# Shared expert of a decoder layer: ten up products in the attention's last steps, the last group behind the experts, one block to the end

### What is the reference?

```python
def reference(x, ctx_512, ...):
    x = x + self_attention(layernorm(x))          # 16 heads, 4 key/value groups, 64 tokens a sequence
    x = x + cross_attention(layernorm(x), ctx_512) @ Wc.T + bc
    return x + ffn(layernorm(x))

def ffn(hidden_states, ...):                      # 4096 tokens of 256; 64 experts of 176; capacity 96
    x = hidden_states.reshape(-1, H)
    scores = jax.nn.softmax(x @ gate_weight.T, axis=-1)
    ...                                           # best 3 of 8 groups of experts, best 6 experts in them
    oh = jax.nn.one_hot(flat, E, dtype=jnp.int32)
    pos = jnp.sum(jnp.cumsum(oh, axis=0) * oh, axis=-1) - 1
    slot = flat * C + jnp.minimum(pos, C - 1)     # what overflows an expert shares its last slot
    buf = jnp.zeros((E * C, H), x.dtype).at[slot].set(x[tok]).reshape(E, C, H)
    g = jnp.einsum('ech,emh->ecm', buf, Wg)
    u = jnp.einsum('ech,emh->ecm', buf, Wu)
    out = jnp.einsum('ecm,ehm->ech', jax.nn.silu(g) * u, Wd).reshape(E * C, H)
    yk = out[slot].reshape(T, K, H)
    y = jnp.sum(yk * topk_w[..., None].astype(yk.dtype), axis=1)
    shared = jax.nn.silu(x @ Sg.T) * (x @ Su.T) @ Sd.T      # 352 wide
    return (y + shared).reshape(B, S, H)
```

### What was edited?

The shared weights are loaded during the attention's last steps, and ten of the up products (all six of group 0, four of group 1) are put in the attention's steps 64 to 72, one a step and two in the last; ScalarE saves the first six. Group 0's gate then works on the saved values. GpSimd takes the last token's bits two groups earlier. Two late pieces, in place of eight, stand ahead of the experts; 18 are spread over all the experts' slots, and the last group's ten stand behind the experts, its four down products behind most of the overflow's share. The final phase is merged into the expert phase, without a barrier: the queue waits for the last additions to the sums, and GpSimd and VectorE go on from their own semaphores. The buffers for the sums lie in the input of the shared expert and in weight buffers, so groups 3 and 7 are loaded last.

```diff
+GE = 5
+MC = [(0, 128), (128, 128), (256, MS - 256)]
+AT = {2 * NT + k: (k,) for k in range(8)} | {2 * NT + 8: (8, 9)}
+SAVED = 6
+SOON = SAVED + 4
...
+                if g == 2 * NG + 1:
+                    sp.wait_ge(s_sc, 4 * (2 * NG - 1))
+                    sp.dma_start(mem["sgu"], w["sgu"].rearrange("(c p) n -> p c n", p=128)).then_inc(s_shw, 16)
+                    sp.dma_start(mem["sd"][:, 0:2, :], w["sd"][0:256].rearrange("(c p) n -> p c n", p=128)).then_inc(s_shw, 16)
+                    sp.dma_start(mem["sd"][0:MS - 256, 2, :], w["sd"][256:MS]).then_inc(s_shw, 16)
...
+            def shared_up(k):
+                i, u = k // 6, k % 6
+                (m0, n), half = MC[u // 2], u % 2
+                if k == 0:
+                    pe.wait_ge(s_shw, 48)
+                    pe.wait_ge(s_sub, 2 * NT)
+                if u == 0:
+                    pe.wait_ge(*saved(("XN1", NG + i)))
+                if k >= 4:
+                    pe.wait_ge(s_shs, k - 3)
+                for c in range(2):
+                    at = half * MS + m0
+                    last = nc.tensor.matmul(mem["banks"][(k + 2) % 4][0:n, :], mem["sgu"][:, c, at:at + n],
+                                            xnT[:, c, TOK * i:TOK * (i + 1)], start=c == 0, stop=c == 1)
+                last.then_inc(s_shu, 1)
...
+                for k in AT.get(m, ()):
+                    shared_up(k)
...
+            def shared_save(k):
+                n, half = MC[k // 2][1], k % 2
+                act.wait_ge(s_shu, k + 1)
+                nc.scalar.copy(mem["su" if half else "sg"][0:n, k // 2, :], mem["banks"][(k + 2) % 4][0:n, :]).then_inc(s_shs, 1)
...
+                for k in AT.get(m - 1, ()):
+                    if k < SAVED:
+                        shared_save(k)
...
+    y0 = xnT[:].rearrange("p c n -> p (c n)").rearrange("p (g t e) -> p g t e", t=GT, e=E)
+    wgu_words = wgu[:].rearrange("p j n -> p (j n)")
+    y1 = [wgu_words[:, GT * E * g:GT * E * (g + 1)] for g in range(5)]
+    y1 += [tk[:, GT * E * g:GT * E * (g + 1)] for g in range(2)]
+    y1 = [y.rearrange("p (t e) -> p t e", e=E) for y in y1] + [sh]
...
-    AHEAD = 8
+    AHEAD = 2
+    BEHIND = len(LATE) - 6 - GT
+    SLOTS = {(NE - 1) * (k - AHEAD) // (BEHIND - AHEAD): k for k in range(AHEAD, BEHIND)}
+    ORDER = [g for g in range(NG) if g % 4 != 3] + [g for g in range(NG) if g % 4 == 3]
+    NO = 2 * (NG - 1)
 
     def at_slot(e):
 
-        k = AHEAD + e // 2
-        return k if e % 2 == 0 and k < len(LATE) else None
-
-    s_in = sem("shared_weights")
+        return SLOTS.get(e)
...
-            sp.dma_start(sgu[:], w["sgu"].rearrange("(c p) n -> p c n", p=128)).then_inc(s_in, 16)
-            sp.dma_start(sd[:, 0:2, :], w["sd"][0:256].rearrange("(c p) n -> p c n", p=128)).then_inc(s_in, 16)
-            sp.dma_start(sd[0:MS - 256, 2, :], w["sd"][256:MS]).then_inc(s_in, 16)
...
+            for h in range(2):
+                sp.dma_start(lastsb[NE * h:NE * (h + 1), :], w["lasts"]).then_inc(s_last, 16)
+            sp.wait_ge(s_gu, NE)
+            sp.wait_ge(s_d, NE)
+            sp.wait_ge(s_over, 1)
+            sp.wait_ge(s_add, GE)
+            for k in range(2):
+                sp.wait_ge(s_s[k], 16 * NE // 2)
+            for g in ORDER:
+                if g == 3:
+                    sp.wait_ge(s_late, BEHIND + 6)
+                sp.dma_start(y0[:, g], sums[0][g]).then_inc(s_y[g], 16)
+                sp.dma_start(y1[g], sums[1][g]).then_inc(s_y[g], 16)
...
             def early_up(g):
                 for u in range(6):
-                    if g >= 1:
-                        pe.wait_ge(s_sil, 6 * (g - 1) + u + 1)
+                    if ups(g, u) <= 0:
+                        continue
+                    if g >= 2:
+                        pe.wait_ge(s_sil, silus(g - 1, u))
...
-            pe.wait_ge(s_in, 48)
-            early_up(0)
...
+            def overflow(b):
+                if b >= 6:
+                    pe.wait_ge(s_xo, b - 5)
+                for t in range(2):
+                    at = 256 * (b % NG) + 128 * t
+                    rows = weight_rows(NG + b // 2)
+                    last = nc.tensor.matmul(P[b % 6][:, E * t:E * (t + 1)], wt[rows, at:at + 128], lastsb[rows, :],
+                                            start=True, stop=True)
+                last.then_inc(s_ov, 1)
+
+            for k in range(BEHIND, BEHIND + 6):
+                late(k)
+            pe.wait_ge(s_last, 32)
+            pe.wait_ge(s_over, 1)
+            pe.wait_ge(s_xe, NE)
+            pe.wait_ge(s_o, NE)
+            for b in range(NO):
+                overflow(b)
+            for k in range(BEHIND + 6, len(LATE)):
+                late(k)
+            for b in range(NO, 2 * NG):
+                overflow(b)
...
+                    if g == 0:
+                        nc.scalar.activation(sg[0:m, c, :], sg[0:m, c, :], ACT.Silu).then_inc(s_sil, 1)
+                        continue
...
+            for k in range(BEHIND, BEHIND + 6):
+                late_silu(k)
+            for i, g in enumerate(ORDER):
+                act.wait_ge(s_res, i + 1)
+                act.dma_start(out_rows[g], X[:, GT * g:GT * (g + 1), :]).then_inc(s_out, 16)
+            act.wait_ge(s_out, 16 * NG)
...
+            last_token()
             nc.gpsimd.iota(tk[:], pattern=[[-UNIT, NT * 64]], base=NT * 128 * UNIT, channel_multiplier=0,
                            allow_small_or_imprecise_dtypes=True).then_inc(s_tk, 1)
             add(0)
             hidden(2)
             add(1)
-            last_token()
...
-            for k in range(2):
-                pool.wait_ge(s_s[k], 16 * NE // 2)
+            for g in ORDER:
+                pool.wait_ge(s_y[g], 32)
+                nc.gpsimd.tensor_tensor(y0[:, g], y0[:, g], y1[g], ALU.add).then_inc(s_sum, 1)
...
-def final_phase(nc, ctx, mem, w):
...
+            dve.wait_ge(s_add, GE)
+            dve.wait_ge(s_ladd, GT * (NG - GE - 1))
+            for k in range(BEHIND, BEHIND + 6):
+                late_drain(k)
+            for b in range(NO):
+                overflow(b)
+            for i, g in enumerate(ORDER):
+                if i == 2:
+                    for k in range(BEHIND + 6, len(LATE)):
+                        late_drain(k)
+                    dve.wait_ge(s_ladd, GT * (NG - GE))
+                    for b in range(NO, 2 * NG):
+                        overflow(b)
+                dve.wait_ge(s_sum, i + 1)
                 dve.wait_ge(s_xo, 2 * g + 2)
-                rows = slice(GT * g, GT * (g + 1))
-                nc.vector.tensor_tensor(X[:, rows, :], X[:, rows, :], y0[:, rows, :], ALU.add).then_inc(s_x, 1)
+                x = X[:, GT * g:GT * (g + 1), :]
+                nc.vector.tensor_tensor(x, x, y0[:, g], ALU.add).then_inc(s_res, 1)
```

More of the change, by code:

```diff
@@ L254, in attention_phase @@
     s_te = sem("experts_step")
+    s_shw = sem("shared_weights")
+    s_shu = sem("shared_up")
+    s_shs = sem("shared_saved")
     s_pk = sem("pack_matrix")
@@ L985, in _ @@
                     residual(m - 1)
-GE = 5
 def late_pieces():
@@ L1008, in moe_phase @@
         mem[k] for k in ("xg", "xT", "sil", "hid", "wcol", "own", "lastone", "lastrow"))
+    lastsb = mem["lastsb"]
     P = mem["banks"]
-    sgu, sd, wgu, wd = w["sgu_sb"], w["sd_sb"], w["wgu_sb"], w["wd_sb"]
+    sgu, sd, wgu, wd = mem["sgu"], mem["sd"], w["wgu_sb"], w["wd_sb"]
     s_w = w["s_w"]
-    MC = [(0, 128), (128, 128), (256, MS - 256)]
+    y0 = xnT[:].rearrange("p c n -> p (c n)").rearrange("p (g t e) -> p g t e", t=GT, e=E)
[3 more added lines that the diff above has]
+    y1 = [y.rearrange("p (t e) -> p t e", e=E) for y in y1] + [sh]
+    sums = [y[0:NT * 128, :].rearrange("(g t p) e -> g p t e", p=128, t=GT) for y in w["sums"]]
+    out_rows = w["out"].rearrange("(g t p) e -> g p t e", p=128, t=GT)
     XP, GP, DP = P[0:2], P[2:4], P[4:6]
@@ L1016, in moe_phase, with ups, silus @@
     LD = {(g, t): k for k, (kind, g, t) in enumerate(LATE) if kind == "D"}
-    AHEAD = 8
-    def at_slot(e):
-        k = AHEAD + e // 2
-        return k if e % 2 == 0 and k < len(LATE) else None
-    s_in = sem("shared_weights")
+    AHEAD = 2
[3 more added lines that the diff above has]
+    NO = 2 * (NG - 1)
+    def at_slot(e):
+        return SLOTS.get(e)
+    def ups(g, u):
+        return 6 * g + u + 1 - SOON
+    def silus(g, u):
+        return u // 2 + 1 if g == 0 else 3 + 6 * (g - 1) + u + 1
     s_one = sem("columns")
@@ L1063, in moe_phase @@
     s_l = [sem(f"last_stored{j}") for j in range(EB)]
+    s_last = sem("lasts")
+    s_y = [sem(f"sums_loaded{g}") for g in range(NG)]
+    s_ov = sem("overflow_rows")
+    s_xo = sem("overflow_added")
+    s_sum = sem("sum")
+    s_res = sem("result")
+    s_out = sem("stored")
     def late_drained(k):
@@ L1145, in rows_t @@
                     pe.wait_ge(s_xe, e - 1)
+                elif e == 0:
+                    pe.wait_ge(s_list, 2)
                 for c in range(2):
@@ L1178, in _ @@
```

(38 more changed lines are left out.)

### Where does the old version spend its time?

How to read it: one execution, slowest core, us unless ns; L and a number is a source line. 1 busy time by engine, 2 the same in 40 slices (tenths; PEclk the granted TensorE clock), 3 DMA queues, 4 the chain that set the end, 5 groups by cost and what they waited for, 6 DMA issues and landing times. The chain is left out here.

```text
span 786.1 us, 17024 instructions
## 1 busy us (share of the span) xinstructions
PE 663.1 (84%) x6417; PEld 479.6 (61%) x6417; DVE 452.3 (58%) x1142; ACT 337.1 (43%) x636; POOL 347.1 (44%) x380
## 2 busy tenths in 40 slices
PE   1699999998799989999853999799999999985092
PEld 0366666666677667667622465458788789874072
DVE  3266766678868989899757592113333334432067
ACT  2377777767658767676531322112222222221000
POOL 5012222213534354343121346546776777667263
PEclk9899999999989999999975999899999999998555
DMA  7123333255453322221116300017999999984298
GB/s 234 27 58 83 76 80 66 66 93 103 104 101 72 70 70 59 51 63 35 35 40 176 107 1 0 2 50 184 235 241 250 239 247 253 271 229 58 32 359 279
DMA packets 112065, 94.27 MB, mean 120 GB/s; under 512 B 59761, under 2 KB 95857, under 8 KB 111985
## 3 DMA queue, kind: packets, MB, share of 16 engines
q1 hardware_dynamic: 96368, 74.57, 35.7%
q0 software_dynamic: 10240, 14.16, 10.1%
q10 hardware_dynamic: 5376, 4.46, 1.8%
HBM read 60.26 MB, written 24.50 MB: 108 GB/s over the span
## 5 line engine op out<-in xcount | busy, mean ns | idle before, releaser
L1304 POOL DMA_INDIRECT sum_d<-outs,targets x64 | 91.8, 1434 | 40.4 <-issue 15.8
L745 DVE TENSOR_REDUCE mx<-Sc 128x16 f32<-128x1024 f32 x64 | 78.3, 1223 | 36.7 <-PE Sc L415 36.4
L1159 PE MATMUL bank<-xT,wgu_sb 128*88 128x96 f32 x1024 | 95.1, 246 | 0.3 <-ACT xT L1228 0.3
L1104 PE MATMUL bank<-xnT,sgu_sb 128*128 128x512 f32 (+1 forms) x192 | 87.8, 607 | 8.7 <-DMA sd_sb<-in_sd_dram 8.7
L1159 PEld LDWEIGHTS bank<-xT,wgu_sb 128*88 128x88 f32 x1024 | 89.3, 157 | 0.6 <-issue 0.5
L621 ACT COPY ET<-ring 128x512 f32<-128x512 f32 x128 | 68.9, 589 | 40.5 <-PE ring L427 37.9
L443 PEld LDWEIGHTS O<-vbd,ET 128*64 128x64 f32 x2048 | 66.5, 138 | 29.4 <-issue 16.7
L749 DVE TENSOR_TENSOR E<-Sc,mx 128x1024 f32<-128x1024 f32 x64 | 78.4, 1225 | 6.9 <-DVE mx L745 0.5
L1373 DVE TENSOR_TENSOR hid<-sil,bank 88x192 f32<-88x192 f32 x64 | 22.4, 350 | 104.2 <-ACT sil L1234 104.2
L427 PE MATMUL ring<-ident,E 128*128 128x128 f32 x512 | 69.7, 280 | 12.3 <-ACT E L660 12.3
L443 PE MATMUL O<-vbd,ET 128*64 128x34 f32 x2048 | 73.6, 225 | 3.6 <-ACT ET L621 3.0
(11 more groups left out here) (179 smaller groups left out, 1110.0 us busy)
## 6 DMA issues: line engine op xcount, KB each, us to landing
wgu_sb<-in_wgu_dram SPq DMA_DIRECT2D x64, 352.0 KB
wd_sb<-in_wd_dram SPq DMA_DIRECT2D x64, 176.0 KB
sum_d<-zeros SPq DMA_DIRECT2D x16, 524.0 KB, 6.3
y<-sum_d SPq DMA_DIRECT2D x16, 512.0 KB, 9.7
kbd<-kT SPq DMA_DIRECT2D x248, 32.0 KB, 2.2
X<-in_x_dram SPq DMA_DIRECT2D x8, 512.0 KB, 6.6
rows_d<-xhT SPq DMA_DIRECT2D x8, 512.0 KB, 3.0
out_dram<-X ACTq DMA_DIRECT2D x8, 512.0 KB, 4.9
```

What stands on the lines that cost most here:

```text
L745: nc.vector.reduce_max(mx[:, m % 2, :], sc, AX.X).then_inc(s_mx, 1)
L1104: last = nc.tensor.matmul(out[0:m, :], sgu[:, e, k * MS + m0:k * MS + m0 + m], xnT[:, e, TOK * g:TOK * (g + 1)], start=e == 0, stop=e == 1)
L1159: last = nc.tensor.matmul(GP[e % 2][0:MH, CAP * u:CAP * (u + 1)], wgu[:, j, 4 * MH * c + MH * u:4 * MH * c + MH * (u + 1)], xT[:, e % 2, c ...
L1304: pool.indirect_dma_start(w["sums"][e % 2], bass.IndirectOffsetOnAxis(ap=targets[:, e:e + 1], axis=0), outs[:, e % EB, :], None, compute_o ...
```

### How long did it take before?

| | before |
|---|---|
| median of 3 runs | 786.46 us (784.27 to 787.48) |
| profiled execution, its own time | 788.03 us |
| its span | 786.1 us |
| TensorE busy | 663.1 us (84%) |
| VectorE, ScalarE, GpSimd busy | 452.3, 337.1, 347.1 us |
| DMA | 94.27 MB, mean 120 GB/s |
| TensorE idle from 380 to 419 us | 15.8 us |
| TensorE idle from 419 us to its first product of the expert phase | 7.6 us, until the shared weights are in |
| six up products, four down products of one group at the full clock | 10.46 us, 5.36 us |
| one expert on TensorE with no piece beside it (690 us on) | 2.35 us |
| DMA engines busy from 533 to 735 us | 176 us |
| first load of the sums to the end | 744.5 to 786.1 us |

### What was expected?

Bounds taken: TensorE's order before the experts, GpSimd's gathers and additions in them. First expert at about 503 us, a 190 us loop to 693, loads at 696, 42 us more: 738 us, range 722 to 758, 0.96 faster.

### Faster or slower?

The kernel now needs 5.5% less time.

| | before | after |
|---|---|---|
| median | 786.97 us (784.27 to 791.48, 4 runs) | 743.56 us (742.16 to 746.73, 4 runs) |
| ratio | | 0.9449, 95% interval 0.9394 to 0.9503 |
| span of the profiled execution | 786.1 us | 740.7 us |
| expert phase starts | 419.1 us | 417.6 us |
| token lists transposed and copied | 501.8 us | 477.2 us |

The change takes 43.4 us off. The span is 45.4 us shorter, and the table tells where: the first expert starts 35.2 us sooner, from there to the last addition nothing changes (201.6 and 201.7 us), the first load comes 8.4 us sooner behind that addition, and the rest of the end is 2.1 us shorter. A kernel's time is some 2 us longer than the span of the same execution (742.72 and 740.7 us after the change).

The account below looks back on a forecast made before the run.

Parts of the forecast that it names:

- TensorE's order ahead of the lists binds: Before the experts: the lists wait 19.1 us for transposition behind up products; ten of 30 go, 17.4 us less.
- the early weights 7.6: Before the experts: TensorE starts 7.6 us sooner, since its weights are there.
- the 19 forecast: Token lists: products, earlier weights and the delay in the routing together bring them 19 us sooner.
- The ten products delay the routing in the attention by 6 us: Attention: the ten fill 15.8 us of TensorE's idle time, but on the routing chain; 6 us of delay estimated.
- Six late pieces ahead of the experts are worth about 9 us: Between lists and first expert: six late pieces no longer stand ahead of the experts, about 9 us.
- the forecast 503: Start of the experts: the first expert moves from 531 to about 503 us.
- The expert loop shrinks from 203 to 190 us: Expert loop: TensorE's pace 2.8 us an expert, under GpSimd's about 3; 190 us in place of 203.
- the load on the DMA engines: Expert loop: the DMA engines were busy for 176 us of its 203 us; 190 us estimated.
- Without the barrier the first load comes 2.5 us behind the last addition: End: the sums' loads start about 2.5 us after the last addition, in place of 10.4 us.
- the end keeps its 42 us: From the first load on: 42 us stay, since loads and stores fill it.
- what might hold the stores up: Slower case, at the end: overflow's products and last group end after the loads, holding the stores up by 25 us.

### Why the forecast of 738 us was near, and which step of it missed

The main cause of the gain is that TensorE gets to the token lists and to the first expert sooner. VectorE had the lists ready 19.1 us before TensorE transposed them, and the experts hang on that: the first expert moved from 531.1 to 496.0 us, 35.2 of the 45.4 us by which the span shrank. With the ten up products alone put back behind the attention the kernel took 760.69 in place of 743.56 us, and with the early load of their weights put back too 765.77 us. The end gives the rest: from the last addition to the end 53.4 us before and 43.0 after. The six late pieces of the shared expert that no longer stand ahead of the experts were not run alone: from the lists to the first expert it took 29.3 us before and 18.8 after, 10.5 less, and 18 such pieces put ahead of the experts cost 28.5 us, which makes 9.5 for six. The sum 17.1 + 5.1 + 9.5 + 10.4 is 42.1 of the 43.4 us measured; its last term is read from the two profiles.

- *TensorE's order ahead of the lists binds, and ten products at 1.74 us are worth 17.4 us, the early weights 7.6.* Right for the products, 17.1 us in the run. The early load brought 5.1 by the medians, but the four runs with it put back lie between 762.29 and 770.53 us, so 7.6 isn't excluded; in the trace the lists came 6.7 us later for it, counted from the start of the expert phase. The lists came 24.7 us sooner, not the 19 forecast, for the reason in the next point.
- *The ten products delay the routing in the attention by 6 us.* Too much: the expert phase began at 417.6 us, and at 419.1 before. Profiles of one and the same attention differ by 4 us in this, so a mean says more: 419.9 us over the five kernels with the ten products in the attention (417.6 to 421.6), 418.5 over the three without (416.9 to 419.4). That is 1.4 us for 17 us of work, and less than what these profiles can resolve. The products fill gaps in which TensorE waited for VectorE and GpSimd. The stretches from 400 us on show it, before and then after (busy time of PE, PEld, DVE, ACT, POOL; granted clock; DMA share; GB/s):

```profile
400.00:405.00 5.00, 4.00 (x10) 1.99 (x11) 1.84 (x14) 2.70 (x6) 1.58 (x3) 0.50 0.50 147
405.00:410.00 5.00, 3.90 (x19) 1.46 (x17) 1.14 (x3) 0.88 (x2) 0.00 (x0) 0.73 0.05 11
410.00:415.00 5.00, 0.00 (x0) 0.00 (x0) 3.57 (x29) 0.59 (x2) 1.24 (x2) 0.62 0.00 0
```

```profile
400.00:405.00 5.00, 5.00 (x12) 1.42 (x10) 0.21 (x1) 2.18 (x5) 0.73 (x1) 1.00 0.55 157
405.00:410.00 5.00, 5.00 (x25) 2.77 (x25) 2.89 (x15) 1.96 (x4) 0.00 (x0) 1.00 0.01 3
410.00:415.00 5.00, 5.00 (x13) 2.09 (x11) 2.48 (x22) 0.00 (x0) 1.96 (x3) 1.00 0.00 0
```

  TensorE is now busy throughout, and its granted clock is 1.00 where it was 0.50 to 0.73. It is the ten products that do this: with them alone put back behind the attention the same stretches are at 0.50, 0.84 and 0.50 again:

```profile
400.00:405.00 5.00, 4.23 (x8) 1.06 (x6) 0.06 (x1) 1.07 (x2) 0.73 (x1) 0.50 0.56 157
405.00:410.00 5.00, 1.70 (x17) 1.23 (x16) 2.80 (x14) 1.48 (x3) 0.00 (x0) 0.84 0.00 0
410.00:415.00 5.00, 1.37 (x10) 1.29 (x11) 2.87 (x24) 0.00 (x0) 1.96 (x3) 0.50 0.00 0
```

  The routing products of the last group took 3.65 us before, in the row below, and with the ten put back; they take 1.93 after:

```profile
403.68 3.65 PE L480 MATMUL ring<-xnT,gate 128*64 128x512 f32 x4 [0.77 <-ACT xnT L640]
```

- *Six late pieces ahead of the experts are worth about 9 us.* Nearly right, 10.5 us in the profiles and 9.5 by what the 18 cost. The first expert came at 496.0, 7 us ahead of the forecast 503, most of it from the attention's delay that did not come.
- *The expert loop shrinks from 203 to 190 us, since evenly spread pieces let GpSimd run at its own pace.* This is the step that failed. The 203 us reach to the end of the last addition, 1.4 us behind its start; in this measure the loop took 203.1 us after and 203.0 before (201.7 and 201.6 to its start). The forecast took the pace to be TensorE's at first and GpSimd's later, and added up GpSimd's instructions with gaps. It named the load on the DMA engines, but put at nothing the wait of an addition for an earlier one to land. Its waits ahead of all 64 additions, before and after:

```profile
POOL sum_d L1304 <- DMA sum_d<-outs,targets: 10.6, 8, 2.2
...
POOL sum_d L1304 <- DVE outs L1383: 10.2, 10, 1.8
POOL sum_d L1304 <- DVE wcol L1366: 3.7, 6, 0.8
```

```profile
POOL sum_d L1413 <- DMA sum_d<-outs,targets: 14.2, 13, 2.1
...
POOL sum_d L1413 <- DVE outs L1493: 6.8, 8, 1.3
POOL sum_d L1413 <- DVE wcol L1476: 6.5, 6, 2.4
```

  What it waits for from VectorE stayed (13.9 and 13.3 us); what it waits for earlier additions to land rose from 10.6 to 14.2. Between the gathers of expert 8 and expert 63 alone the first went from 12.8 to 10.7 us and the second from 6.7 to 11.4. The even spread of the pieces took neither away. The kernel lets each of the two sums take one addition at a time, and the chain of the changed kernel that ended last has landings of additions and of gathers (start and us), the last of these behind the loop:

```profile
562.53 5.74 DMA sum_d<-outs,targets
568.34 5.96 DMA xg<-rows_d,tokens
...
610.17 6.37 DMA sum_d<-outs,targets
617.31 4.65 DMA sum_d<-outs,targets
...
697.70 3.36 DMA sum_d<-outs,targets
```

  At 610.17 us an addition is issued, it lands 6.37 us later, and the next on the same sum goes out at 617.31. That is 3.6 us an expert in this stretch, where GpSimd's own instructions and gaps are 3.0 and the loop's mean is 3.2. The chain isn't made of such landings throughout: up to 561 us it runs through TensorE's products, and behind that landings of additions and of gathered rows take turns with them and with GpSimd's instructions; behind the loop, where an addition lands in 3.36 us, two take 4.1. With four sums in place of two (of which the end still loads two) and the loop's bytes as they were, the time from the gather of expert 8 to that of expert 63 fell from 178.0 to 162.5 us and the kernel to 727.03; the waits of both kinds, 22.1 us of that stretch, were 5.4. With a third of the weights' bytes left out the loop fell to 164.7; with all of TensorE's pieces out of the loop it fell only to 176.6. The Trainium skill, "DMA: Bandwidth & Descriptors", section "Rules for kernel authors", says why the wait can't just be dropped: an accumulating DMA reads its destination and writes it later, and a write in between is lost. No run here shows such a loss. That the kernel before was held by the same wait was not tested by a run; its loop had the same length, 178.6 us, with less of this wait in it (6.7 us), so why the even spread gained nothing is shown for the kernel after and open for the kernel before.
- *Without the barrier the first load comes 2.5 us behind the last addition, and the end keeps its 42 us.* Nearly right: counted as the forecast did, from the end of that addition, the load came 2.0 us behind it, and the end took 39.6 us. The forecast named the overflow's products and the last group as what might hold the stores up. They do stand in the chain that ends last, but the overflow's first fourteen blocks ran at the full clock from 695.6 to 707.2 us, over the last addition and the first loads, and the DMA engines were busy from the first load on, as they were before. The chain that ended last in the changed kernel has these among its pieces behind the last addition (start, us):

```profile
714.07 5.49 PE ring L1183 x12
719.55 2.31 PE Sc L1276 x8
724.30 2.34 DVE X L1618
```

  The first of these rows are twelve of the last group's down products, behind 4.06 us in which TensorE waited; they took 5.49 us, and the twelve before them 2.86, with a granted clock of 0.66 from 712 to 722 us and 1.00 in the ten us before. With a barrier of all engines put back between the last additions and the loads, and these products behind it, the kernel took 759.96 us, 16.4 more. Its profile was 17.6 us longer: 7.4 to the first load, 7.1 from there to the end, where those products ran at half the clock with the results behind them, and 3.0 ahead of the last addition.

So the forecast came within 6 us of the time partly by luck, through misses of opposite sign: 7 us too late into the loop, 13 us too short in it, and an end 3 us too long, which leaves the span of 740.7 us some 3 us over the forecast; the time is 2 us longer than the span, which the forecast left out. The main cause was the one forecast. The loop's length was taken from a sum of instructions, where additions also wait for earlier ones to land.

### What carries over to other kernels?

Before giving a stage less time for a better balance, look at what its slowest queue waits for, and add to the instructions of that queue the landing of what each of them must wait for; an engine's pace from its instructions alone is a lower bound. Work that can run in another stage's gaps can be nearly free there (1.4 us for 17 us of products here), and may keep TensorE's clock up besides. At the end of a kernel, a barrier can cost more than its own time: here 7.4 us to the first load, and 7.1 us more in what stands behind it.

### What did the runs show of the hardware that was not expected?

- An addition of 96 rows of 1 KB into memory holds GpSimd for 1.40 to 1.44 us and lands 3.36 us after its start while little else moves, and 4.65 to 6.37 us after it while the weights are loaded, in the landings on the chain of the changed kernel. With four sums in place of two the 64 additions landed 5.2 us after their issue in the median, and this no longer held the next one up. The Trainium skill, "Perfetto Trace Analysis", section "DMA Instruction — SWDGE (GPSIMD)", says that the profiler ends such an instruction when its descriptors are made and not when the data has moved; this trace agrees, 1.41 against 3.36 us for the last one.
- TensorE's granted clock was 1.00 from 400 to 415 us with ten products more in the attention, and 0.50 to 0.73 there without. With the barrier put back it was 0.50 behind 13.1 us in which TensorE was idle, and it was still 0.50 from 712 to 732 us, where the engine was busy with the overflow's products throughout. The Trainium skill, "TensorE: Matmul & The Clock Gate", section "What's actually happening", says that a gate sets the clock by how busy the engine has been, with 1.2 GHz after idling. The fall over the idle time agrees with it, 0.52 from 702 to 712 us, against 1.00 in the kernel that has no barrier there. The 20 busy us at 0.50 behind it do not follow from it, and why the clock stayed there is open.
